# Folding a bias into the projected features with one-row matmuls, in a fused spectral and graph convolution

## The chip, the cores and the metric

The kernel runs on one core of one Trainium2 chip. The metric is the device time of one execution in microseconds, the median of several executions. The kernel before takes 633.59 us (three runs, 633.21 to 634.74).

## The reference

N = 4096 nodes, C = 128 channels, all in float32. `adj` is a 4096 x 4096 matrix that serves both as the eigenvectors of the first layer and as the graph of the second.

```python
def _L0_gnn_ref(x, evals, evecs, t):
    t_eff = jnp.clip(t[0], 1e-08, None)
    x_spec = jnp.einsum('nk,nc->kc', evecs, x)
    coefs = jnp.exp(-evals * t_eff)[:, None]
    return jnp.einsum('nk,kc->nc', evecs, coefs * x_spec)

def _L1_gnn_ref(inputs, adj, W, b):
    adj_hat = adj + jnp.eye(N, dtype=adj.dtype)
    deg = jnp.sum(adj_hat, axis=1, keepdims=True)
    adj_norm = adj_hat / deg
    pre_sup = inputs @ W
    return jnp.tanh(adj_norm @ pre_sup + b)

x = _layernorm(x + _L0_gnn_ref(x, evals, adj, t), axis=-1)
x = _layernorm(x + _L1_gnn_ref(x, adj, W, b), axis=-1)
```

Since `deg` is the row sum of `adj_hat`, the rows of `adj_hat / deg` sum to one. So `(adj_hat / deg) @ (inputs @ W) + b` equals `(adj_hat @ (inputs @ W + b)) / deg`.

## The kernel before

There are three stages, and the 64 MB of `adj` is streamed from HBM in the first and again, in parts, in the other two.

Stage 1 (to about 208 us) computes `x_spec`. TensorE multiplies in float32r, so each float32 operand is split into a high part (ScalarE, a copy that rounds) and a low part (VectorE or GpSimd, a subtraction), and each product is three matmuls: high by high, low by high, high by low. ScalarE's copies also sum the rows of `adj`, from which `deg` and its reciprocal `rdeg` come.

Stage 2 computes the spectral layer for eight groups of 512 rows. For each step of the order `STEP`, VectorE transposes a block of `adj` into `vt` (line 583), ScalarE rounds it into `hi` (line 447), GpSimd subtracts (line 399; on some steps VectorE, line 590), and TensorE multiplies (`product`, lines 741 to 747). Some steps (`whole`) skip the split and are multiplied as float32 (line 741). When group g has its spectral sum, `ending2` follows on all engines, spread over the next steps: the sum is transposed, x added, the rows normalised, transposed back (line 804) and projected. The projection is the part that the change touches on TensorE: four matmuls by `w_sb` at line 810 write `x1 @ W` in the layout rows by channels into the bank `acc2(g)`, and one at line 813 writes the same in the layout channels by rows into the bank `acc3(g, g)`; this is the identity's share of `adj_hat`. `xw_done` is then set; ScalarE rounds `acc2(g)` into `p_hi` (line 508) and, for four groups, copies half of it unsplit into `full` (line 507); VectorE makes `p_lo` (line 665). From then on these parts are multiplied by every block of `adj` that needs them, also inside stage 2, in the same steps as the spectral products.

Stage 3 (the visits marked `NG`, from about 500 us) finishes the graph sums of all groups from the remaining blocks. When a group's sum is complete, `ending3(row, since)` runs on all engines. `since` counts steps after the end of the sum, and each engine meets its own part when its own program gets to that position. ScalarE copies the sum (since 0, line 520), TensorE transposes it back (since 1, line 820, sets `sumT_done`), VectorE multiplies by `rdeg` and adds the bias with four instructions (since 2, line 676, sets `pre3`), ScalarE takes the tanh of all four parts at once (since 3, line 523), VectorE adds x (since 4, line 682) and makes the statistics (since 5, lines 641 to 650), GpSimd makes the inverse deviation (lines 389 to 393), and ScalarE normalises and issues the store (since 9, lines 487 and 527). The eight endings are known as rows 0 to 7, in order of time; rows 6 and 7 end eight steps apart.

The order of the work is fixed by the programs: every engine executes its list in order, and a wait holds everything behind it on that engine. VectorE is two steps ahead of ScalarE (`AHEAD`), TensorE three behind it (`LAG`); `vt`, `hi` and `lo` have six slots (`RING`), and VectorE's transpose waits until TensorE has left the slot. ScalarE also issues half of the loads of `adj` (line 320).

Of the kernel before, what the change touches and what calls it, by code (L numbers as in the profile page):

```python
# [27 lines left out]
def spectral_then_graph_conv(nc, x, adj, evals, t, W, b, out):  # L28
# [13 lines left out]
    ALU = mybir.AluOpType  # L42
    ACT = mybir.ActivationFunctionType

    P = 128
    N, C = x.shape
    assert C == P and N % (4 * P) == 0
    R = 4
    CW = 512
    NG = N // (R * P)  # L50
    NK = N // CW
    JB = CW // P
# [144 lines left out]
    with ctx:  # L197
        def sb(name, shape, dt=f32):
            return ctx.enter_context(nc.sbuf_tensor(name, shape, dt))
# [29 lines left out]
        full = sb("full", [P, NK - WHOLE_FROM, 2 * C])  # L229
        stage = sb("stage", [P, 2, CW])  # L230
        saves = sb("saves", [P, 2, CW])
        ident = sb("ident", [P, P])
        w_sb = sb("w_sb", [P, C])
        b_bc = sb("b_bc", [P, C])
# [6 lines left out]
        rdeg = sb("rdeg", [P, NG, R])  # L241
# [17 lines left out]
        def acc2(g):  # L259
            return ps[:, g % 2, :]  # L260

        def acc3(g, visit):
            return ps[:, bank3(g, visit), :]
# [4 lines left out]
        x_in = [sem("x_in_even"), sem("x_in_odd")]  # L268
        w_in, b_in, ev_in, t_in, deg_out, deg_in = map(sem, ("w_in", "b_in", "ev_in", "t_in", "deg_out", "deg_in"))
        stored = sem("stored")  # L270
        ident0, ident_ready, mhalf_ready, eps_ready = map(sem, ("ident0", "ident_ready", "mhalf_ready", "eps_ready"))
        negt_ready, ev_turned, evT_done, coef_ready = map(sem, ("negt_ready", "ev_turned", "evT_done", "coef_ready"))
        xhi_ready, x_ready = sem("xhi_ready"), sem("x_ready")
        hi1_ready, lo1_ready, pool_lo1_ready, mm1_done = map(sem, ("hi1_ready", "lo1_ready", "pool_lo1_ready", "mm1_done"))
# [4 lines left out]
            sem, ("acc_out", "accT_done", "h_ready", "st2", "mv2", "ag2", "ve2", "pw2", "rs2", "x1_ready"))  # L279
        x1T_done, x1T_ready, xw_done, phi_ready, p_ready, saved = map(  # L280
            sem, ("x1T_done", "x1T_ready", "xw_done", "phi_ready", "p_ready", "saved"))
        deg_s, sum3, sumT_done, pre3, tanh_ready, y_ready = map(
            sem, ("deg_s", "sum3", "sumT_done", "pre3", "tanh_ready", "y_ready"))
        st3, mv3, ag3, ve3, pw3, rs3, out_ready = map(sem, ("st3", "mv3", "ag3", "ve3", "pw3", "rs3", "out_ready"))

        def wait_lo1(eng, q):
# [81 lines left out]
        @blk.gpsimd  # L368
        def _(pool):
            nc.gpsimd.memset(ident[:, :], 0.0).then_inc(ident0, 1)  # L370
            pool.wait_ge(ident0, 1)
            nc.gpsimd.affine_select(out=ident[:, :], in_=ident[:, :], compare_op=ALU.not_equal, fill=1.0,
                                    base=0, pattern=[[-1, P]], channel_multiplier=1).then_inc(ident_ready, 1)
            nc.gpsimd.memset(mhalf[:, :], -0.5).then_inc(mhalf_ready, 1)
            nc.gpsimd.memset(eps_sb[:, :], EPS).then_inc(eps_ready, 1)
            pool.wait_ge(mhalf_ready, 1)
            pool.wait_ge(eps_ready, 1)

            for q in LATE_POOL:
                k, h = q // 2, q % 2  # L380
                pool.wait_ge(hi1_ready, PAIRS * LAST + (q + 1))
                nc.gpsimd.tensor_tensor(lo[:, q % RING1, :],  # L382
                                        raw[:, k, 2 * h:2 * h + 2, :].rearrange("p r n -> p (r n)"),
                                        hi[:, q % RING1, :].bitcast(f32), ALU.subtract).then_inc(pool_lo1_ready, 1)

            def inverse_deviation(par, n, mv_sem, ve_sem, pw_sem, rs_sem):

                pool.wait_ge(mv_sem, n + 1)
                nc.gpsimd.tensor_tensor(veps[:, par, :], mv[:, par, :, 1], eps_sb[:, :], ALU.add).then_inc(ve_sem, 1)
                pool.wait_ge(ve_sem, n + 1)  # L390
                nc.gpsimd.tensor_tensor(rstd[:, par, :], veps[:, par, :], mhalf[:, :], ALU.pow).then_inc(pw_sem, 1)  # L391
                pool.wait_ge(pw_sem, n + 1)
                nc.gpsimd.tensor_tensor(shift[:, par, :], neg_mean[:, par, :], rstd[:, par, :], ALU.mult)\
                    .then_inc(rs_sem, 1)

            for p in range(POSITIONS):
                if p < STEPS and not whole(p) and not on_vector(p):
                    pool.wait_ge(hi_ready, SPLIT_COUNT[p])
                    nc.gpsimd.tensor_tensor(lo[:, slot(p), :], vt[:, slot(p), :], hi[:, slot(p), :].bitcast(f32),  # L399
                                            ALU.subtract).then_inc(pool_lo_ready, 1)  # L400
                for g in range(NG):
                    if since2(p, g) == 4:
                        inverse_deviation(g % 2, g, mv2, ve2, pw2, rs2)
                for row in range(NG):
                    if since3(p, row) == 5:
                        inverse_deviation(row % 2, row, mv3, ve3, pw3, rs3)

        @blk.scalar
        def _(act):
# [102 lines left out]
            def ending3(row, since):  # L512
                g, par = ENDINGS[row], row % 2
                acc = acc3(g, NG)
                if since == 0:
                    act.wait_ge(mm_done, END3[g] + 1)
                    act.wait_ge(xw_done, NG)
                    if row >= 2:
                        act.wait_ge(sumT_done, row - 1)
                    nc.scalar.activation(stage[:, par, :], acc, ACT.Copy).then_inc(sum3, 1)  # L520
                if since == 3:
                    act.wait_ge(pre3, row + 1)
                    nc.scalar.activation(acc, acc, ACT.Tanh).then_inc(tanh_ready, 1)
                if since == 9:
                    normalise(acc, par, g, row, rs3, out_ready)
                    act.wait_ge(out_ready, row + 1)
                    act.dma_start(out_v[g // 2, g % 2], x_sb[:, g, :]).then_inc(stored, 16)
# [20 lines left out]
        def _(dve):  # L548
# [120 lines left out]
            def ending3(row, since):  # L669
                g, par = ENDINGS[row], row % 2  # L670
                acc = acc3(g, NG)
                if since == 2:
                    dve.wait_ge(sumT_done, row + 1)
                    dve.wait_ge(deg_in, 16 * NG)
                    for r in range(R):
                        last = nc.vector.scalar_tensor_tensor(
                            out=acc[:, r * C:(r + 1) * C], in0=acc[:, r * C:(r + 1) * C],
                            scalar=rdeg[:, g, r:r + 1], in1=b_bc[:, :], op0=ALU.mult, op1=ALU.add)
                    last.then_inc(pre3, 1)
                if since == 4:  # L680
                    dve.wait_ge(tanh_ready, row + 1)
                    nc.vector.tensor_tensor(acc, acc, x_sb[:, g, :], ALU.add).then_inc(y_ready, 1)
                if since == 5:
                    dve.wait_ge(y_ready, row + 1)
                    row_stats(acc, par, st3)
                    mean_and_var(par, row, st3, ag3, mv3)

            dve.wait_ge(b_in, 16)
            for p in range(AHEAD, POSITIONS):
                if p + AHEAD < STEPS:  # L690
                    turn_step(p + AHEAD)
# [10 lines left out]
        def _(pe):  # L702
# [92 lines left out]
            def ending2(g, since):  # L795
                if since == 1:
                    pe.wait_ge(acc_out, g + 1)
                    for r in range(R):
                        last = nc.tensor.transpose(acc2(g)[:, r * C:(r + 1) * C], spread(stage[:, 0, :], r), ident[:, :])
                    last.then_inc(accT_done, 1)  # L800
                if since == 8:
                    pe.wait_ge(x1_ready, g + 1)
                    for r in range(R):
                        last = nc.tensor.transpose(acc2(g)[:, r * P:(r + 1) * P], x_sb[:, g, r * C:(r + 1) * C],
                                                   ident[:, :])
                    last.then_inc(x1T_done, 1)
                if since == 10:
                    pe.wait_ge(x1T_ready, g + 1)
                    for m in range(JB):
                        nc.tensor.matmul(acc2(g)[:, m * C:(m + 1) * C], stage[:, 1, m * P:(m + 1) * P], w_sb[:, :],  # L810
                                         start=True, stop=True)

                    nc.tensor.matmul(acc3(g, g), w_sb[:, :], stage[:, 1, :].rearrange("c (m q i) -> c q m i", m=JB, q=QN),  # L813
                                     start=g == 0, stop=g == 0).then_inc(xw_done, 1)

            def ending3(row, since):
                if since == 1:
# [4 lines left out]
                    last.then_inc(sumT_done, 1)  # L822

            pe.wait_ge(w_in, 16)
            for p in range(AHEAD, POSITIONS):
                if 0 <= p - LAG < STEPS:
                    products(p - LAG)
                for g in range(NG):
                    ending2(g, since2(p, g))
                for row in range(NG):  # L830
                    ending3(row, since3(p, row))
# [23 lines left out]
```

## Time and profile before

| | before |
|---|---|
| median of three runs | 633.59 us |
| the profiled execution | 633.21 us |
| its span, first to last instruction | 631.4 us |
| TensorE matmul busy | 585.1 us (93%) |
| VectorE busy | 521.2 us (83%) |
| ScalarE busy | 398.1 us (63%) |
| GpSimd busy | 361.4 us (57%) |
| mean granted TensorE clock | 0.982 |

Busy time is given as a share of the span. The chain that ended last is found by going back from the last instruction, at each step to what released it. A float32 matmul stands as two records in the trace, each with its own weight load; a transpose or a float32r matmul as one. The duration of one record contains its latency: what a record costs TensorE in a stream is the distance between starts, which the chain shows.

### The profile page before, as it was taken

To read this page: it belongs to the slowest core of one execution; us is meant where nothing else is said; L and a number is where in the kernel's file an instruction comes from. 1 tells how busy PE (TensorE), PEld (TensorE's weight loads), DVE (VectorE), ACT (ScalarE), POOL (GpSimd) and SP (SyncE) were. 2 spreads that over 40 slices of the span, in tenths; PEclk is the share of its full clock that TensorE was granted. 3 is DMA by queue.
4 is the path that set the end of the run, shared out by engine and by line. 5 is a ranking of instruction groups with operands and counts; after the bars stand their busy time and mean duration, and the time that the engine had idled before them with its cause. 6 is when DMAs were issued, how large, how long until landed. Compare 5 with 4: busy or idle time off the path is not lost.

```text
span 631.4 us, 7997 instructions
## 1 busy us (share of the span) xinstructions
PE 585.1 (93%) x2450; PEld 447.5 (71%) x2450; DVE 521.2 (83%) x620; ACT 398.1 (63%) x859; POOL 361.4 (57%) x189
## 2 busy tenths in 40 slices
PE   2999999999996789999999999999999979989992
PEld 2888878778774456667888888888888856646561
DVE  3899889898887999698889989596776587988992
ACT  4899999999986644545565654545443454545552
POOL 0000000000131988877999999768886789875861
PEclk9999999999999799999999999999999989999997
DMA  8999999999999999999977899197995499999101
GB/s 277 388 387 387 387 387 387 387 387 387 387 329 329 275 301 263 284 274 260 317 222 199 246 299 310 50 269 198 249 247 134 135 348 328 348 271 323 47 18 50
DMA packets 141290, 174.68 MB, mean 277 GB/s; under 512 B 6852, under 2 KB 105412, under 8 KB 141256
## 3 DMA queue, kind: packets, MB, share of 16 engines
q1 hardware_dynamic: 88976, 121.68, 60.7%
q10 hardware_dynamic: 52280, 52.58, 30.3%
q8 instruction: 17, 0.28, 0.2%
q14 instruction: 17, 0.14, 0.1%
HBM read 172.13 MB, written 2.11 MB: 276 GB/s over the span
## 4 chain that ended last, share of the span: by engine, by line
PE 70%; DVE 8%; DMA 7%; POOL 5%; ACT 4%; issue 3%; ACTq 2%; SPq 0%; POOLq 0%; DVEq 0%
PE ps L745 13%; PE ps L747 13%; PE ps L746 13%; PE ps L721 7%; DMA raw<-in_adj_dram 7%; PE ps L722 7%; PE ps L723 7%; PE ps L741 6%; POOL lo L399 4%; DVE vt L583 4%; ACTq L320 2%; ACT hi L432 2%; PE ps L810 1%; PE ps L813 1%; POOL rstd L391 1%
## 5 line engine op out<-in xcount | busy, mean ns | idle before, releaser
L399 POOL TENSOR_TENSOR lo<-vt,hi 128x1024 fp32r<-128x1024 f32 x129 | 326.7, 2561 | 59.9 <-ACT hi L447 59.3
L583 DVE STREAM_TRANSPOSE vt<-raw 128x1024 f32<-128x1024 f32 x184 | 222.0, 1227 | 58.7 <-PE ps L747 48.3
L447 ACT ACTIVATE hi<-vt 128x1024 fp32r<-128x1024 f32 x163 | 169.9, 1061 | 115.2 <-DVE vt L583 99.2
L566 DVE TENSOR_TENSOR lo<-raw,hi 128x1024 fp32r<-128x1024 f32 x124 | 153.4, 1240 | 21.7 <-ACT hi L432 19.2
L432 ACT ACTIVATE hi<-raw 128x512 fp32r<-128x512 f32 x256 | 158.4, 622 | 13.2 <-PE ps L723 5.1
L382 POOL TENSOR_TENSOR lo<-raw,hi 128x1024 fp32r<-128x1024 f32 x4 | 10.7, 2679 | 180.5 <-ACT hi L432 180.5
L721 PE MATMUL ps<-hi,xg_hi 128*128 128x512 f32 x256 | 102.7, 401 | 8.0 <-DVE lo L566 6.8
L745 PE MATMUL ps<-hi,s_hi 128*128 128x512 f32 x232 | 99.4, 428 | 9.9 <-issue 5.2
L722 PE MATMUL ps<-lo,xg_hi 128*128 128x512 f32 x256 | 101.0, 394 | 0.0
L723 PE MATMUL ps<-hi,xg_lo 128*128 128x512 f32 x256 | 100.8, 394 | 0.0
L745 PE MATMUL ps<-hi,p_hi 128*128 128x512 f32 x206 | 88.7, 431 | 6.7 <-POOL lo L399 6.6
L747 PE MATMUL ps<-hi,s_lo 128*128 128x512 f32 x232 | 91.4, 394 | 0.0
L746 PE MATMUL ps<-lo,s_hi 128*128 128x512 f32 x232 | 91.2, 393 | 0.0
L747 PE MATMUL ps<-hi,p_lo 128*128 128x512 f32 x206 | 81.3, 395 | 0.0
L746 PE MATMUL ps<-lo,p_hi 128*128 128x512 f32 x206 | 81.1, 394 | 0.0
L741 PE MATMUL ps<-vt,full 128*128 128x512 f32 x148 | 69.6, 592 | 0.0
L590 DVE TENSOR_TENSOR lo<-vt,hi 128x1024 fp32r<-128x1024 f32 x34 | 64.0, 1884 | 3.3 <-ACT hi L447 3.3
L721 PEld LDWEIGHTS ps<-hi,xg_hi 128*128 128x128 f32 x256 | 48.7, 190 | 23.3 <-issue 5.7
L745 PEld LDWEIGHTS ps<-hi,s_hi 128*128 128x128 f32 x232 | 44.2, 190 | 25.9 <-issue 9.7
L723 PEld LDWEIGHTS ps<-hi,xg_lo 128*128 128x128 f32 x256 | 48.8, 191 | 10.5
L722 PEld LDWEIGHTS ps<-lo,xg_hi 128*128 128x128 f32 x256 | 48.8, 191 | 9.8
L745 PEld LDWEIGHTS ps<-hi,p_hi 128*128 128x128 f32 x206 | 39.2, 190 | 23.0 <-POOL lo L399 12.6
(63 smaller groups left out, 505.6 us busy)
## 6 DMA issues: line engine op xcount, KB each, us to landing
raw<-in_adj_dram SPq DMA_DIRECT2D x64, 1024.0 KB, 14.2
raw<-in_adj_dram SPq DMA_DIRECT2D x88, 512.0 KB, 9.6
raw<-in_adj_dram ACTq DMA_DIRECT2D x88, 512.0 KB, 11.4
late_raw<-in_adj_dram SPq DMA_DIRECT2D x8, 512.0 KB, 11.6
late_raw<-in_adj_dram ACTq DMA_DIRECT2D x8, 512.0 KB, 13.4
xn<-in_x_dram SPq DMA_DIRECT2D x8, 256.0 KB, 12.3
x_sb<-in_x_dram SPq DMA_DIRECT2D x8, 256.0 KB, 13.7
out_dram<-x_sb ACTq DMA_DIRECT2D x8, 256.0 KB, 2.9
```

What stands on the lines that cost most here:

```text
L399: nc.gpsimd.tensor_tensor(lo[:, slot(p), :], vt[:, slot(p), :], hi[:, slot(p), :].bitcast(f32), ALU.subtract).then_inc(pool_lo_ready, 1)
L432: last = nc.scalar.activation(hi[:, q % RING1, (r % 2) * CW:(r % 2 + 1) * CW], raw[:, k, r, :], ACT.Copy, accum_out=rsum[:, v, r * NK + k: ...
L447: nc.scalar.activation(hi[:, slot(s), :], vt[:, slot(s), :], ACT.Copy).then_inc(hi_ready, 1)
L566: nc.vector.tensor_tensor(lo[:, q % RING1, :], raw[:, k, 2 * h:2 * h + 2, :].rearrange("p r n -> p (r n)"), hi[:, q % RING1, :].bitcast(f3 ...
L583: nc.vector.transpose(vt[:, slot(s), :].rearrange("p (m a i) -> p m a i", m=2, a=RB), load_buffer(st.load).rearrange("p (a m e i) -> p e m ...
L721: nc.tensor.matmul(ps[:, k, :], xh, ah, start=first and r == 0, stop=False)
L722: nc.tensor.matmul(ps[:, k, :], xh, al, start=False, stop=False)
L723: last = nc.tensor.matmul(ps[:, k, :], xl, ah, start=False, stop=final and r == R - 1)
L741: return nc.tensor.matmul(out_t, full[:, STEP[s].unit - WHOLE_FROM, jj * C:(jj + 1) * C], vt[:, slot(s), jj * CW:(jj + 1) * CW], start=sta ...
L745: nc.tensor.matmul(out_t, vh, ah, start=start, stop=False)
L746: nc.tensor.matmul(out_t, vh, al, start=False, stop=False)
L747: return nc.tensor.matmul(out_t, vl, ah, start=False, stop=stop)
```

## The change

The bias is added where the features are projected. After each of the four matmuls of line 810, a matmul with a single row of contraction (`ones` as the stationary operand, the bias as the moving one) adds the bias to the same 128 columns of `acc2(g)`. After the matmul of line 813, four such matmuls (the bias as the stationary operand, `ones` as the moving one) add it to `acc3(g, g)`. `xw_done` is set by the last. In stage 3, VectorE's four instructions at since 2 are gone, with `pre3`; ScalarE waits for `sumT_done` and takes the tanh in four instructions of 128 columns, each with `rdeg` as its scale. VectorE's wait for the bias ahead of stage 2 moves to TensorE, and GpSimd fills `ones` at the start.

```diff
+        ones = sb("ones", [1, P])
...
+            nc.gpsimd.memset(ones[:, :], 1.0).then_inc(ones_ready, 1)
...
                 if since == 3:
-                    act.wait_ge(pre3, row + 1)
-                    nc.scalar.activation(acc, acc, ACT.Tanh).then_inc(tanh_ready, 1)
+                    act.wait_ge(sumT_done, row + 1)
+                    act.wait_ge(deg_in, 16 * NG)
+                    for r in range(R):
+                        last = nc.scalar.activation(acc[:, r * C:(r + 1) * C], acc[:, r * C:(r + 1) * C], ACT.Tanh,
+                                                    scale=rdeg[:, g, r:r + 1])
+                    last.then_inc(tanh_ready, 1)
...
-                if since == 2:
-                    dve.wait_ge(sumT_done, row + 1)
-                    dve.wait_ge(deg_in, 16 * NG)
-                    for r in range(R):
-                        last = nc.vector.scalar_tensor_tensor(
-                            out=acc[:, r * C:(r + 1) * C], in0=acc[:, r * C:(r + 1) * C],
-                            scalar=rdeg[:, g, r:r + 1], in1=b_bc[:, :], op0=ALU.mult, op1=ALU.add)
-                    last.then_inc(pre3, 1)
...
-            dve.wait_ge(b_in, 16)
...
                     for m in range(JB):
-                        nc.tensor.matmul(acc2(g)[:, m * C:(m + 1) * C], stage[:, 1, m * P:(m + 1) * P], w_sb[:, :],
-                                         start=True, stop=True)
+                        out_t = acc2(g)[:, m * C:(m + 1) * C]
+                        nc.tensor.matmul(out_t, stage[:, 1, m * P:(m + 1) * P], w_sb[:, :], start=True, stop=False)
+                        nc.tensor.matmul(out_t, ones[:, :], b_bc[:1, :], start=False, stop=True)
 
                     nc.tensor.matmul(acc3(g, g), w_sb[:, :], stage[:, 1, :].rearrange("c (m q i) -> c q m i", m=JB, q=QN),
-                                     start=g == 0, stop=g == 0).then_inc(xw_done, 1)
+                                     start=g == 0, stop=False)
+                    for m in range(JB):
+                        last = nc.tensor.matmul(acc3(g, g)[:, m * P:(m + 1) * P], b_bc[:1, :], ones[:, :],
+                                                start=False, stop=g == 0 and m == JB - 1)
+                    last.then_inc(xw_done, 1)
...
             pe.wait_ge(w_in, 16)
+            pe.wait_ge(b_in, 16)
+            pe.wait_ge(ones_ready, 1)
```

## Rows read from the trace of the kernel before

**Rows 1.** The page, parts 1 and 4: busy time, and the chain by engine.
```profile
PE 585.1 (93%) x2450; PEld 447.5 (71%) x2450; DVE 521.2 (83%) x620; ACT 398.1 (63%) x859; POOL 361.4 (57%) x189
PE 70%; DVE 8%; DMA 7%; POOL 5%; ACT 4%; issue 3%; ACTq 2%; SPq 0%; POOLq 0%; DVEq 0%
```
**Rows 2.** Busy time in stretches: start:end, length, PE, PEld, DVE, ACT, POOL, clock, DMA, GB/s.
```profile
290.00:330.00 40.00, 40.00 (x183) 32.80 (x182) 35.19 (x36) 23.70 (x32) 36.95 (x18) 1.00 1.01 271
...
440.00:490.00 50.00, 50.00 (x228) 41.22 (x227) 34.37 (x34) 23.06 (x31) 37.48 (x17) 1.00 0.82 208
...
526.00:560.00 34.00, 33.41 (x123) 21.93 (x121) 30.70 (x49) 16.93 (x23) 30.51 (x19) 1.00 1.11 316
560.00:590.00 30.00, 27.36 (x93) 16.43 (x92) 26.69 (x47) 14.99 (x24) 20.56 (x14) 1.00 0.93 266
```
**Rows 3.** The chain in order of time, at groups 0 and 7: start, us, what.
```profile
256.53 0.89 PE ps L810 x8
257.42 0.86 PE ps L813 x2
...
524.31 0.89 PE ps L810 x8
525.20 0.86 PE ps L813 x2
```
**Rows 4.** One line each, 810 and 707: duration in ns min/median/max, first and last start.
```profile
L810 PE MATMUL ps<-w_sb,stage x64: 270/275/275, 256.4 to 524.9; 128*128 128x128 f32 x64
...
L707 PEld LDWEIGHTS ps<-ident,ev_v x8: 175/219/219, 5.6 to 6.3; 4*128 4x128 f32 x8
```
**Rows 5.** TensorE's timeline, transposes between products at 271 us.
```profile
271.42 0.63 PE L799 MATMUL ps<-ident,stage 128*128 128x128 f32 x4
271.81 0.48 PE L745 MATMUL ps<-hi,s_hi 128*128 128x512 f32 x1
```
**Rows 6.** The chain from 549 to 591 us.
```profile
550.93 1.02 DVE ps L676 x4
...
561.35 0.50 PE ps L745
561.86 0.24 PE ps L746
...
565.58 2.61 ACTq L320
...
572.20 1.09 DVE ps L676 x4
...
579.75 1.09 DVE ps L676 x4
...
590.25 0.50 PE ps L745
```
**Rows 7.** Groups of instructions by line: count, busy us, mean ns, idle before.
```profile
L487 ACT ACTIVATE x_sb<-ps,shift,rstd 128x128 f32<-128x128 f32 x64 | 23.9, 454 | 4.2 <-POOL shift L393 4.0
...
L676 DVE SCALAR_TENSOR_TENSOR ps<-ps,rdeg,b_bc 128x128 f32<-128x128 f32 x32 | 8.8, 342 | 4.4 <-PE ps L820 4.4
...
L523 ACT ACTIVATE ps<-ps 128x512 f32<-128x512 f32 x8 | 4.7, 582 | 15.6 <-DVE ps L676 15.6
```
**Rows 8.** The timeline of the last ending: start, us, engine, line, idle before.
```profile
619.97 1.50 ACT L487 ACTIVATE x_sb<-ps,shift,rstd 128x128 f32<-128x128 f32 x4
620.13 0.56 PEld L820 LDWEIGHTS ps<-ident,stage 128*128 128x128 f32 x4 [1.51 <-ACT stage L520]
620.13 0.75 PE L820 MATMUL ps<-ident,stage 128*128 128x128 f32 x4 [0.69 <-ACT stage L520]
620.92 1.13 DVE L676 SCALAR_TENSOR_TENSOR ps<-ps,rdeg,b_bc 128x128 f32<-128x128 f32 x4 [4.39 <-PE ps L820]
621.51 0.55 ACTq L527 DMA_DIRECT2D out_dram<-x_sb  x1
622.10 0.58 ACT L523 ACTIVATE ps<-ps 128x512 f32<-128x512 f32 x1 [0.62 <-DVE ps L676]
622.72 0.70 DVE L682 TENSOR_TENSOR ps<-ps,x_sb 128x512 f32<-128x512 f32 x1 [0.66 <-ACT ps L523]
```

More of the change, by code:

```diff
@@ L270, in spectral_then_graph_conv @@
         stored = sem("stored")
-        ident0, ident_ready, mhalf_ready, eps_ready = map(sem, ("ident0", "ident_ready", "mhalf_ready", "eps_ready"))
+        ident0, ident_ready, mhalf_ready, eps_ready, ones_ready = map(
+            sem, ("ident0", "ident_ready", "mhalf_ready", "eps_ready", "ones_ready"))
         negt_ready, ev_turned, evT_done, coef_ready = map(sem, ("negt_ready", "ev_turned", "evT_done", "coef_ready"))
@@ L281, in spectral_then_graph_conv @@
             sem, ("x1T_done", "x1T_ready", "xw_done", "phi_ready", "p_ready", "saved"))
-        deg_s, sum3, sumT_done, pre3, tanh_ready, y_ready = map(
-            sem, ("deg_s", "sum3", "sumT_done", "pre3", "tanh_ready", "y_ready"))
+        deg_s, sum3, sumT_done, tanh_ready, y_ready = map(
+            sem, ("deg_s", "sum3", "sumT_done", "tanh_ready", "y_ready"))
         st3, mv3, ag3, ve3, pw3, rs3, out_ready = map(sem, ("st3", "mv3", "ag3", "ve3", "pw3", "rs3", "out_ready"))
```

## The prediction, made before the run

> **What bounds the kernel now.** I read the busy shares first, then the chain of waits, then busy time by stretch. TensorE is busy 93% of the span and carries 70% of the chain; VectorE has 83% but only 8% of the chain [rows 1]. An average over stages doesn't say where an added matmul costs its full price, so the stretches matter more: from 290 to 500 us TensorE is busy without a gap, 40.00 us of 40.00 in the first stretch of it and 50.00 of 50.00 in a later one [rows 2]. The projections of groups 2 to 6 lie in there. For the others the chain decides: the eight records of line 810 and the two of line 813 are pieces of the chain at group 0 and at group 7 [rows 3], and so they are at each of the six groups between (eight places in all). Whatever is put between line 810 and `xw_done` lengthens a path that has no slack. Only from about 545 to 590 us, and in the last 12 us, does the chain leave TensorE for longer, and there VectorE's line 676, which the change removes, stands on it [rows 6].
>
> **Added on TensorE.** Per group there are eight float32 matmuls of 128 columns: four into `acc2(g)`, four into `acc3(g, g)`. A float32 matmul is two records, as 64 records for 32 matmuls at line 810 show [rows 4]. In the chain eight such records take 0.89 us, 0.111 each; their own 275 ns is latency that overlaps [rows 3, 4]. That row has 128 rows of contraction and the new matmuls have one. Does one row make them cheaper? The nearest row is the set of small transposes at line 707, whose weight loads have 4 partitions and 128 columns: they start from 5.6 to 6.3 us, eight of them, so 0.1 us apart, at the start of the kernel, with no discount for 4 rows that I can see [rows 4]. So I take the full 0.111 us. Eight groups by 16 records by 0.111 us is 14.2 us, 1.78 us a group. Bounds: below, one row costs nothing, 0; above, the price of changing between one row and 128.
>
> That price: within a group the stream changes between 128 rows and one row ten times (into `ones` and out again four times, and once in and out around the four of `acc3`). No row shows such a change. Changes between kinds of matmul that are there are cheap: four transposes between products at 271.42 are followed by the next product 0.39 us later [rows 5], which is even under four times 0.111. A TensorE that has run dry is the other end: at 561.35 its first product takes 0.50 us of the chain instead of 0.24, 0.26 more [rows 6]. Eighty changes cost between 0 and 20.8 us. I take 0, by the nearest row, and keep the other end for a rival.
>
> The Trainium skill speaks to both. Its page "TensorE: Matmul & The Clock Gate", section "LDWEIGHTS (loading the stationary operand)", says that a weight load's time goes by its columns and not by its rows of contraction; by that rule, the 0.111 us stands. Its page "TensorEngine Tiling (Array Packing)", section "Key Properties", says that a change of tiling mode drains TensorE; if a one-row operand is run as such a mode, the sum would lie near the upper end. No row of this trace shows which holds here.
>
> **Does anything hide the 14.2 us?** What waits for `xw_done` is ScalarE's rounding into `p_hi`, with the `hi` copies of later steps behind it, then VectorE's `p_lo`, then TensorE's products that need it. All of these come later by what TensorE itself is late, so the wait costs nothing extra and hides nothing. Groups 0 to 7 cost their full 1.78 us. What can give time back is the idle time of TensorE later: 0.59 us of 34 from 526 to 560 and 2.64 us of 30 from 560 to 590 [rows 2], 3.2 us in all. From 590 to 619 the chain is almost solid TensorE.
>
> **Removed on VectorE.** 32 instructions, 8.8 us of VectorE's time [rows 7]. On the chain stand three of the eight sets before 590 us: 1.02, 1.09 and 1.09 us [rows 6]; the others lie beside TensorE's products (row 7's set is priced below). The gain is not 3.2 us. The set at 550.93 feeds the statistics, then GpSimd's inverse deviation, behind which GpSimd's next `lo` waits, then TensorE at 561.35. With it gone, this comes 1.0 us earlier. But after it the chain goes through ScalarE's issue of a load at 565.58 that takes 2.61 us [rows 6] while the DMA engines are saturated [rows 2]; that one is released by earlier transfers and not by VectorE. It partly gives back what group 7 added, since the transfers in flight don't start later by those 1.78 us; I estimate the delay carried past 568 us at 13.2 us, 1.0 less than 14.2, whichever of the two causes it. The sets at 572.20 and 579.75 feed the wait at 590.25, and there TensorE's small remaining gaps are worth about 1.0 us. Together I take 2.0 us back. Bounds: 0 back, if six slots of the ring simply let VectorE wait longer, and 3.2 back, all of TensorE's idle time.
>
> **Moved on ScalarE.** One instruction of 512 columns, 0.58 us, becomes four of 128 columns. The nearest row is line 487, four instructions of 128 columns out of the same memory, with a scale per partition: 1.50 us a set [rows 8]. So each ending costs ScalarE 0.92 us more, 7.4 us in all. In seven of the eight endings this lies in time when ScalarE sat waiting: it waited 15.6 us for line 676 at the eight tanhs [rows 7], and its share is 63% [rows 1]. In the last ending nothing covers it. There one would expect to gain the 1.13 us of line 676, with the tanh starting when the transposes end at 620.88. It won't: ScalarE normalises row 6 until 621.47 and issues its store from 621.51 to 622.06, both ahead of the tanh in its program, and the tanh starts at 622.10 [rows 8]. Line 676 had just ended at 622.05, so its removal uncovers ScalarE's own work. The tanh starts at the same distance as now and takes 1.50 instead of 0.58 us: the tail is 0.9 us longer. Bounds: 1.0 us shorter, were the order on ScalarE no limit and the four cheap, to 1.2 us longer.
>
> The fill of `ones` and TensorE's two new waits cost nothing: the bias is issued in the first microseconds, and TensorE comes to these waits at about 208 us.
>
> **The sum.** The profiled execution took 633.21 us, 1.8 us more than its span of 631.4. 633.2 + 14.2 - 2.0 + 0.9 = 646.3. The median of the runs is 0.4 us above that execution, so against it I say 646.5 us, 2.0% slower. The likeliest case's own range is 643 to 650.
>
> **Rivals.**
> 1. Every change between one row and 128 rows makes TensorE run dry. For it: nothing in this trace bounds the price, and one isolated start costs 0.26 us. Against it: changes between the kinds that do occur are free [rows 5]. At the full 0.26 us it is 633.2 + 14.2 + 20.8 - 1.1, 667 us; at half of it 657. It decides from 0.05 us a change. Chance 24%, 10% of it above 660.
> 2. The one-row matmuls overlap others or are shorter. At half the price, 7.1 us, the time is 639. Against it is line 707, whose 4-row loads get no discount. Chance 10% for 633 to 642.
> 3. Not slower: the new matmuls are nearly free. Place: the 128 new records between line 810 and `xw_done`; price: with 3.2 us of idle time given back and 0.9 us lost at the end, there are 2.3 us to spend, 0.018 us a record. Below that the time is at or under 633.2, and 631 at nothing. Only if a record with one row hid wholly behind its neighbours would this hold; the chain has no such record of 128 columns. Chance 4%.
> 4. It does what it says but VectorE was the hidden bound: then all 3.2 us come back and the tail gains 1.0, 643. This is the low end of the forecast's case.
>
> **How the numbers follow.** Forecast's case (643 to 650) 62%, rival 1 24%, rival 2 10%, rival 3 4%. The range from 641 to 660 leaves out 10% above and about as much below. A change under 0.3%, 1.9 us, could not be told from none. Slower by more than that: 96%; within it 2%; faster 2%.
>
> **What would show it.** Right: some 128 new matmul records whose starts are 0.111 us apart, so the ten pieces of group 2 to 6 in the chain become 26 and take 3.5 us instead of 1.75; stretches of TensorE without a gap as now; TensorE's busy time up by about 14 us; ScalarE's tanh at the last ending starting right after the store's issue, four in 1.5 us. Wrong: starts in the new stretch more than 0.15 us apart (rival 1) or under 0.06 (rivals 2 and 3); a tanh that starts right after the transposes; TensorE's idle time after 545 us unchanged.

## The result

The changed kernel takes 675.18 us (median of four executions, 666.05 to 681.46), against 633.91 us for the kernel before in the same comparison. The ratio to before is 1.057, 95% interval 1.046 to 1.068. Ratios here and below leave out executions more than 1.5% above the fastest of the same kernel, here those of 676.32 and 681.46 us and, of the kernel before beside the first four experiments, one of 1209.72 us. It is slower, as forecast, but by three times as much: the forecast was 646.5 us, with a range up to 660. Measured again it took 672.39 us, 1.0541 (1.0497 to 1.0585) of before.

Its executions differ much more than those of before (633.21 to 634.74), and they order themselves by the mean granted TensorE clock: 666.05 us at 0.976, 667.65 at 0.974 (the profiled one), 674.04 at 0.964, 676.32 at 0.961, 681.46 at 0.952.

The page of the changed kernel: busy time, and the granted clock in 40 slices.

```profile
PE 619.1 (93%) x2578; PEld 469.7 (71%) x2578; DVE 510.2 (77%) x588; ACT 400.9 (60%) x883; POOL 360.7 (54%) x190
PEclk9999999999995999999979999799999999999997
```

TensorE has the expected 128 more records, but 34 us more of busy time and not 14 [rows 1]. Its share is 93% as before: the share doesn't tell that anything became slower. Slices that were at 9 in stage 2 show a 7.

The chain of the changed kernel at group 0, and below it at group 2, as start, us, what. In the changed kernel line 809 is the projection (810 before), 810 the one-row matmul behind it, 812 the second bank's projection (813 before), 815 its four one-row matmuls, 739 and 743 to 745 the products.

```profile
257.60 0.23 PE ps L745
257.83 0.22 PE ps L809 x2
258.05 0.41 PE ps L810 x2
258.46 0.42 PE ps L809 x2
258.88 0.41 PE ps L810 x2
...
260.54 0.41 PE ps L810 x2
260.95 1.05 PE ps L812 x2
262.01 1.08 PE ps L815 x8
263.09 1.06 PE ps L739 x2
...
337.18 1.39 PE ps L812 x2
338.57 2.00 PE ps L815 x8
340.57 0.72 PE ps L743
341.30 0.43 PE ps L744
...
344.71 0.24 PE ps L743
344.95 0.23 PE ps L744
```

A pair of records costs 0.22 us where the stream keeps its kind, the first pair of line 809 for example, and 0.41 or 0.42 wherever it changes between 128 rows and one. Line 812 takes 1.05 instead of 0.86 [rows 3], and line 815 takes 1.08 for eight records, which is 8 x 0.111 and one more 0.19. So a one-row record costs what a full one does, and each change adds 0.19 us, ten times a group: the block from line 809 to the next products, with the change into these, takes 5.5 us and not 1.75 [rows 3] or the predicted 3.5.

At group 2 there is more: from the middle of line 812 the pieces double, 2.00 for line 815 and 0.43 for products that otherwise take 0.23, until 344.7 us. TensorE runs there at 1.2 GHz instead of 2.4. The stretches show it as granted clock (the eighth column; 1.00 is 2.4 GHz, 0.50 is 1.2):

```profile
290.00:330.00 40.00, 40.00 (x177) 31.41 (x176) 29.81 (x32) 21.23 (x25) 32.91 (x15) 1.00 1.07 271
330.00:360.00 30.00, 29.80 (x123) 23.07 (x122) 21.27 (x17) 12.62 (x17) 23.81 (x10) 0.89 0.48 130
...
405.00:440.00 35.00, 35.00 (x146) 27.41 (x145) 18.25 (x15) 13.87 (x22) 23.53 (x11) 0.90 0.38 106
...
560.00:600.00 40.00, 39.35 (x148) 26.08 (x148) 32.20 (x44) 20.30 (x34) 33.67 (x20) 1.00 1.11 304
```

TensorE counts as busy all through both spells of low clock (in the stretch from 330 us it waits 0.20 us, after 355 us, when the clock is back); only the clock tells. They cost 0.11 x 30 and 0.10 x 35, 6.8 us in this execution. Both begin in a group's block of projections and added matmuls, those of groups 2 and 4.

Weight loads of the same block, in the timeline (start, us):

```profile
257.44 0.42 PEld L809 LDWEIGHTS ps<-w_sb,stage 128*128 128x128 f32 x2
257.66 0.38 PE L809 MATMUL ps<-w_sb,stage 128*128 128x128 f32 x2
257.98 0.29 PEld L810 LDWEIGHTS ps<-b_bc,ones 1*128 1x128 f32 x2
257.98 0.48 PE L810 MATMUL ps<-b_bc,ones 1*128 1x128 f32 x2
258.39 0.30 PEld L809 LDWEIGHTS ps<-w_sb,stage 128*128 128x128 f32 x2
```

The load of line 809 at 257.44 is 0.22 us ahead of its matmul, while a product still runs. The load for the one-row matmul is recorded together with its matmul at 257.98, and so is the next load of line 809, at 258.39, which comes behind a one-row matmul. A load takes 0.18 to 0.19 us, which is what a change costs. That the load is taken ahead in the one case and not in the other is read from these starts; what in the engine decides it, they don't show.

### The profile page after: what moved, and what is told of

The parts are those of the page before. It is cut to its first block, busy times and chain, and to the rows that moved or that the text cites. A ratio compares the mean times of both kernels' runs of the same rounds, so it can differ in the third digit from the quotient of the medians.

```text
span 665.9 us, 8247 instructions
## 1 busy us (share of the span) xinstructions
PE 619.1 (93%) x2578; PEld 469.7 (71%) x2578; DVE 510.2 (77%) x588; ACT 400.9 (60%) x883; POOL 360.7 (54%) x190
## 4 chain that ended last, share of the span: by engine, by line
PE 68%; DMA 8%; DVE 7%; ACT 6%; POOL 5%; issue 3%; SPq 1%; ACTq 1%; POOLq 0%; DVEq 0%
PE ps L743 13%; PE ps L745 13%; PE ps L744 13%; DMA raw<-in_adj_dram 8%; PE ps L739 8%; PE ps L719 4%; ACT hi L435 4%; PE ps L720 4%; PE ps L721 4%; POOL lo L402 3%; DVE vt L590 3%; PE ps L810 2%; PE ps L809 2%; PE ps L815 2%; PE ps L812 1%
## 5 line engine op out<-in xcount | busy, mean ns | idle before, releaser
L597 DVE TENSOR_TENSOR lo<-vt,hi 128x1024 fp32r<-128x1024 f32 x34 | 60.4, 1776 | 1.6 <-ACT hi L450 1.6
## 6 DMA issues: line engine op xcount, KB each, us to landing
raw<-in_adj_dram SPq DMA_DIRECT2D x64, 1024.0 KB, 14.2
```

## The experiments

**Is it the change of row count?** The same matmuls with 128 rows:

```diff
-        ones = sb("ones", [1, P])
+        ones = sb("ones", [P, P])          # ones in row 0, zeros below
...
-    nc.tensor.matmul(out_t, ones[:, :], b_bc[:1, :], start=False, stop=True)
+    nc.tensor.matmul(out_t, ones[:128, :], b_bc[:128, :], start=False, stop=True)
...
-    last = nc.tensor.matmul(acc3(g, g)[:, m * P:(m + 1) * P], b_bc[:1, :], ones[:, :],
+    last = nc.tensor.matmul(acc3(g, g)[:, m * P:(m + 1) * P], b_bc[:128, :], ones[:128, :],
```

> The same 64 added float32 matmuls, but with 128 rows of contraction: the ones become a 128 x 128 tile with ones in row 0 and zeros below, and all 128 rows of the bias tile are read. Theory A (each change between one row and 128 rows costs TensorE 0.19 us, ten changes a group, and the thinly used stretch lets the granted clock fall in some executions): the changes are gone, eight records cost 0.89 us, so 633.6 + 14.2 - 2.9 (idle time given back) + 0.6 (last ending) = 645.5 us, with a granted clock of 0.98 and executions within 0.3% of each other. Rival B (the added matmuls are slow for another reason, such as adding at once onto the columns just written): it stays at 666 us or more.

Measured: 645.86 us (645.46 to 647.46), 1.0184 (1.0157 to 1.0211) of before. Theory A holds to 0.4 us, and rival B falls: the adds follow onto the same columns as in the changed kernel. Its chain at group 0:

```profile
257.19 0.22 PE ps L811 x2
257.41 0.22 PE ps L812 x2
...
258.97 0.86 PE ps L814 x2
259.83 0.89 PE ps L817 x8
260.72 1.73 PE ps L741 x4
```

**One row, but two changes a group.** The projections of both banks first, then all eight one-row matmuls (only the first projection has `start=True`; the result is right):

```diff
-    nc.tensor.matmul(out_t, stage[:, 1, m * P:(m + 1) * P], w_sb[:, :], start=True, stop=False)
-    nc.tensor.matmul(out_t, ones[:, :], b_bc[:1, :], start=False, stop=True)
+    nc.tensor.matmul(out_t, stage[:, 1, m * P:(m + 1) * P], w_sb[:, :], start=m == 0, stop=False)
...
+    for m in range(JB):
+        nc.tensor.matmul(acc2(g)[:, m * C:(m + 1) * C], ones[:, :], b_bc[:1, :], start=False, stop=m == JB - 1)
```

> One-row matmuls as in the changed kernel, but all eight of a group behind the projections of both banks: two changes of row count a group instead of ten. Theory A: 8 x 8 x 0.19 = 12.2 us less than the changed kernel, and fewer clock spells: the changed kernel without its two spells (7.5 us) would be at about 660 us, so 648 to 651 us. Rival B (one-row matmuls are slow by themselves): no change from 666 to 681 us.

Measured: 652.77 us (652.13 to 657.07), 1.0309 (1.0263 to 1.0356). The chain shows the two changes, one in the first eight records and one in the products behind (1.93 instead of 1.73):

```profile
256.95 0.89 PE ps L808 x8
257.84 0.86 PE ps L811 x2
258.70 1.08 PE ps L814 x8
259.79 0.89 PE ps L817 x8
260.68 1.93 PE ps L739 x4
```

16 changes at 0.19 are 3.0 us over the run with 128 rows, 648.9 us. The rest is clock: the profiled execution has spells at 290 to 300 us and at 545 to 550 us, worth 3.4 us together. My 648 to 651 was too low because I took these to go with the slow pairs; one-row matmuls in a row bring them too.

**The part on VectorE and ScalarE alone.** The changed kernel with the matmuls of the kernel before at the projections, so that the bias is left out:

```diff
-    nc.tensor.matmul(out_t, ones[:, :], b_bc[:1, :], start=False, stop=True)
...
-    for m in range(JB):
-        last = nc.tensor.matmul(acc3(g, g)[:, m * P:(m + 1) * P], b_bc[:1, :], ones[:, :], ...
```

> The changed kernel without any of the added matmuls (the bias is left out of the result); VectorE's four instructions are gone and ScalarE takes four scaled tanhs per ending. Theory: this gives back TensorE's idle time of some 2.9 us and loses 0.6 us at the last ending: 631.3 us. Rival (the gain is taken by ScalarE's longer tanhs and by the loads): 634 us.

Measured: 631.47 us (631.12 to 632.84), 0.9961 (0.9938 to 0.9984) of before: a gain of 2.5 us by the ratio. Taking work off VectorE is worth this much and no more. TensorE is busy 39.95 of 40 us from 560 to 600 us in this run (before, 27.36 of 30 us from 560 to 590 [rows 2]), so what VectorE's instructions held up is gone:

```profile
560.00:600.00 40.00, 39.95 (x135) 24.24 (x134) 37.00 (x58) 23.38 (x45) 31.47 (x21) 1.00 0.66 209
```

**The matmuls alone.** The kernel before, with the added matmuls of the changed one:

```diff
+    nc.tensor.matmul(out_t, ones[:, :], b_bc[:1, :], start=False, stop=True)
...
+    for m in range(JB):
+        last = nc.tensor.matmul(acc3(g, g)[:, m * P:(m + 1) * P], b_bc[:1, :], ones[:, :], ...
```

> The kernel before with only the added one-row matmuls (the bias is counted twice in the result); stage 3 as before. Theory A: 8 x (1.78 + 1.9) = 29.8 us over before, 663.4 us, plus up to 20 us of clock spells that vary from execution to execution, so 664 to 684 us. If the two parts of the change add up, it is some 2 us above the changed kernel at equal clock. Rival: the slow and varying times come from stage 3 and this one is steady at 648 us.

Measured: 675.47 us (674.42 to 677.39), at clocks of 0.961 to 0.968. The whole loss lies in the matmuls, and the clock falls with them alone too (spells from about 265, 299 and 470 us). Against the changed kernel at the same clock, this can only be compared roughly (a spell moves either by more than the 2.5 us in question).

**What counts as a change?** 64 rows, then 96, then 32, by the same edit as with 128:

```diff
-    nc.tensor.matmul(out_t, ones[:128, :], b_bc[:128, :], start=False, stop=True)
+    nc.tensor.matmul(out_t, ones[:64, :], b_bc[:64, :], start=False, stop=True)
```

> As the run with 128 rows, but the added matmuls read 64 rows (ones in row 0, zeros below). Theory A1 (a weight load is not taken ahead past a matmul of another row layout, whatever the number of rows): 0.19 us at each of ten changes a group, as with one row, so 645.9 + 8 x 10 x 0.19 = 661 us at the clock of the 128-row run, with clock spells on top if these come from the slowed stretch. Rival A2 (the price is only for one row, or goes by the rows used): 646 to 653 us.

Measured: 661.39 us (660.7 to 661.65), as expected to 0.4 us. All four executions are at a clock of 0.984. The chain has the price of the changed kernel, and the stretch of the profiled execution has the full clock:

```profile
258.07 0.41 PE ps L812 x2
258.49 0.42 PE ps L811 x2
```

```profile
220.00:570.00 350.00, 339.73 (x1472) 260.64 (x1472) 257.26 (x271) 164.79 (x219) 274.47 (x128) 1.00 0.86 226
```

> The same with 96 rows. Theory A1a (what counts is a layout in the array that is smaller than the whole, and 96 rows take the whole): 645.9 us, 0.22 us for each pair of records. Theory A1b (any other number of rows counts): 661 us or more, as with 64 rows.

Measured: 646.95 us (645.55 to 648.46), and 0.22 us a pair: 96 rows are no change against 128. What costs is a matmul of 64 rows or fewer next to one of 128, by the four row counts below 128 that were tried (96, 64, one, and 32 below).

```profile
258.01 0.22 PE ps L812 x2
258.23 0.22 PE ps L811 x2
```

The weight loads go with the price. With 96 rows, as with 128, a load starts 0.11 us ahead of its matmul; with 64 rows both are recorded at 258.00, as with one row. The lines with 96 rows:

```profile
258.18 0.30 PEld L812 LDWEIGHTS ps<-b_bc,ones 96*128 96x128 f32 x2
258.29 0.39 PE L812 MATMUL ps<-b_bc,ones 96*128 96x128 f32 x2
```

> As the runs with 128, 96 and 64 rows, with 32 rows (ones in row 0, zeros below). The price of the ten changes a group should be as with 64 rows: 661 us at an unchanged clock. Open is what makes the clock fall with one row and not with 64. Theory C1 (the fewer rows carry operands, the sooner the chip takes the stretch for an idle one, and 32 rows are few enough): 666 us or more and a mean clock under 0.978. Theory C2 (only a layout of one row does it, or 32 rows are enough activity): 661 us, clock 0.984, within 0.3% from execution to execution.

Measured: 664.35 us (663.77 to 666.21), at clocks of 0.977 to 0.982. It is 1.0477 (1.0453 to 1.0501) of before, against 1.0428 (1.0405 to 1.0451) with 64 rows: 3 us more, which is neither C1's 666 us nor C2's 661. The profiled execution has one spell inside stage 2. It begins in group 4's block:

```profile
420.00:425.00 5.00, 5.00 (x18) 3.02 (x18) 1.06 (x1) 0.00 (x0) 0.00 (x0) 0.69 0.00 0
425.00:430.00 5.00, 5.00 (x16) 3.88 (x16) 0.00 (x0) 2.76 (x4) 2.53 (x2) 0.63 0.00 0
```

**The changed kernel again, in the same comparison as 32 rows:**

> The changed kernel as it is, on the same chip as the run with 32 rows. Theory: 661 us plus half of the time that its clock spells last; executions that differ by 5 us and more, ordered by their mean granted clock.

Measured: 672.39 us (665.59 to 678.21), at clocks of 0.972, 0.968, 0.967 and 0.960, in the order of the times from the shortest. One row loses more clock than 32 rows do: that is C1 in kind, though its number for 32 rows missed. With one row the profiled execution has spells at groups 0, 1, 3 and 4 (these lines are from its last two):

```profile
380.00:385.00 5.00, 5.00 (x15) 3.55 (x14) 0.00 (x0) 2.05 (x3) 0.59 (x2) 0.50 0.80 170
...
430.00:435.00 5.00, 5.00 (x15) 3.27 (x14) 0.00 (x0) 1.77 (x4) 0.00 (x0) 0.50 0.00 0
```

Number of rows against time: 128 and 96, 646 and 647 us; 64, 661 us; 32, 664 us; one, 666 to 681 us. The step from 96 to 64 is the price of the changes. Those below 64 are clock: 64 and fewer rows have the same pairs of 0.41 us. Added up over stretches of 5 us between 220 us and the end of TensorE's work, the clock lost is worth 13.7 us in the profiled execution with one row (673.96 us) and 3.4 us in the one with 32 rows (666.21), which leaves 660 and 663 us, near the 661 of 64 rows. Which groups get a spell differs from execution to execution. Between 220 and 500 us, no profiled execution with added matmuls of 64 or more rows has a spell, nor has the kernel before. Near the end of stage 2, where TensorE also waits, the kernel before has one (0.66 at 510 to 515 us). There is only one profiled execution with 64 rows, so that these never lose the clock isn't shown, nor is the reason why fewer rows do.

**A cheaper fold.** The two banks get their bias in other ways:

```diff
-    nc.tensor.matmul(out_t, ones[:, :], b_bc[:1, :], start=False, stop=True)     # four a group
+    nc.tensor.matmul(acc2(g), sel[:, :], bias[:, :].rearrange("k (a c) -> k a c", a=1).to_broadcast([P, JB, C]),
+                     start=True, stop=False)                                     # one, ahead of the projections
...
-    nc.scalar.activation(stage[:, par, :], acc, ACT.Copy).then_inc(sum3, 1)
+    nc.scalar.activation(stage[:, par, :], acc, ACT.Identity, bias=b_col[:, 0:1]).then_inc(sum3, 1)
```

`sel` and `bias` are float32r tiles of 128 rows: ones in rows 0 and 32, and there the high and the low part of the bias. `b_col` is the bias with one channel a partition, loaded from HBM.

> The fold with its price taken down. The 128-column matmuls of one row are replaced: into the rows-by-channels bank goes one float32r matmul of 128 rows and 512 columns (high part of the bias in row 0, low part in row 32, the rest zeros), ahead of the projections; the identity's share of the bias is added by ScalarE as a per-channel bias in its copy of the finished sum, so the other bank gets none. Theory: 8 x 0.23 = 1.9 us over the run that has no added matmuls (631.5 us), 633.3 us, with no change of row count and a clock of 0.98. Rival (the bias operand's repeated columns or the longer ScalarE form cost more): 635 us or more.

Measured: 634.45 us (633.04 to 640.91, ten executions), 1.0011 (0.9985 to 1.0038) of before. The median is 1.1 us over the theory and below the rival's 635 us; the best executions are where expected, and the profiled one, 639.71 us, isn't. There a load of `adj` landed late, at 265 us, and stands in the chain for 17.86 us. No profile of the runs above has a load of over 3 us in its chain after 215 us; that of the run below has one again. The first line is from this run, the second from the next:

```profile
247.38 17.86 DMA raw<-in_adj_dram
...
246.84 17.00 DMA raw<-in_adj_dram
```

**And the last ending in another order on ScalarE:**

```diff
-                if since == 9:
+                if since == (12 if row == NG - 2 else 9):
                     normalise(acc, par, g, row, rs3, out_ready)
```

> The same, and ScalarE normalises and stores the last row but one after the last tanh instead of ahead of it. Theory (the last tanh waits for ScalarE's own normalise and store issue, not for TensorE's transposes): it starts some 1.2 us earlier against the end of TensorE's work, so 1.2 us less than the run before, 632.1 us. Rival (something else ends at the same time): no difference.

Measured: 634.53 us (631.73 to 647.95, ten executions), 1.0 (0.9971 to 1.0029). By the median, the expectation missed. That median is of executions from 631.73 us up, some late as in the run before, so it can't tell 1.2 us. The mechanism is in the timeline: the tanh (line 549) now starts as the transposes end, 1.53 us after the start of line 544's copy, where in the run before it started 2.76 us after it. The profiled execution's span ends 11.4 us after that copy's start instead of 12.6:

```profile
622.59 0.69 ACT L544 ACTIVATE stage<-ps,b_col 128x512 f32<-128x512 f32 x1 [5.27 <-PE ps L760]
623.33 0.75 PE L841 MATMUL ps<-ident,stage 128*128 128x128 f32 x4 [0.78 <-ACT stage L544]
624.12 1.12 ACT L549 ACTIVATE ps<-ps,rdeg 128x128 f32<-128x128 f32 x4 [0.84 <-PE ps L841]
```

**Without the load of the bias as a column:**

```diff
-            act.dma_start(b_col[:, :], b.rearrange("(c o) -> c o", o=1)).then_inc(bcol_in, 16)
...
+            nc.gpsimd.tensor_tensor(stage[:, 1, C:2 * C], b_bc[:, :], ident[:, :], ALU.mult).then_inc(diag_ready, 1)
...
+            nc.vector.tensor_reduce(b_col[:, :], stage[:, 1, C:2 * C], mybir.AxisListType.X, ALU.add).then_inc(bcol_in, 16)
```

> The cheap fold with the last row but one behind the last tanh, and without the load of the bias as a column (128 packets of 4 bytes): GpSimd multiplies the bias tile by the identity and VectorE sums its rows in stage 1. Theory (that load is what made single executions of the two runs before late, through the loads that follow on its queue): 632.1 us, steady, 0.3% under the kernel before. Rival (the lateness has nothing to do with it, as the load is over at 11 us): a median of 634 us with single executions up to 648 us, as before.

Measured: 631.7 us (630.04 to 638.9, twelve executions), 0.9972 (0.995 to 0.9995) of before. This version is faster than the changed kernel by some 40 us and than the one before by 0.3%, at the edge of what can be told. One of twelve executions is above 636 us, against seven of twenty in the two runs with the load and none of 36 of the kernel before beside these runs; and the late landing of 17 us is in both profiles with the load and not in this one. That fits the theory and doesn't show it: the load is over by about 11 us, the late loads of `adj` are issued at 247 us, no row connects them, and the runs with the load were on another chip than this one.

## Why the prediction was wrong

By its own steps, the changed kernel's profiled execution of 667.65 us and the runs say:

- **What bounds the kernel.** Right for the projections. But the chain leaves TensorE for longer not only from about 545 us on: before, TensorE is busy 10.63 of 15 us from 505 to 520 us too, and it waits around 252 and 283 us. The changed kernel waits there as long or longer, so these waits hid nothing.
- **Where the matmuls stand.** Right. All eight groups' blocks are in the chain, with nothing to hide them; the run of the matmuls alone is as slow as the whole change.
- **128 records at 0.111 us, 14.2 us.** Right. With 128 rows, and so without any changes, the total was 645.86 us; the forecast was 646.5 us (its own terms add up to 646.7). With one row, eight records in a row without a change take 0.89 us as well (line 817 of the grouped run).
- **Eighty changes of row count at 0: this is the step that failed.** The measured price is 0.19 us each, 15.4 us in all (661.39 with 64 rows less 645.86 with 128 rows is 15.5). I had bounded it between 0 and 0.26 us [rows 5, 6] and took the end whose row was nearest in form, transposes among products. The 0.39 us read there is a little short, as the chain gives such a set 0.47 us (in the kernel before: `306.69 0.47 PE ps L799 x4`); that still leaves next to nothing for its two changes. But those all have 128 rows, so that row said nothing on the dispute. Neither did line 707's [rows 4], whose loads have 4 rows throughout. With both ends equally unlike the case, the middle (10 us, 657 us in all) would have been the better value, and the range should have reached to the upper end's sum of 667; the median of 675.18 would still have lain outside, for the clock. Rival 1 had the place and the kind of the cost, with 24%. That its 667 us is next to the profiled 667.65 is luck: it has 20.8 us for the changes, and they cost 15.4, with 6.8 of clock.

  The Trainium skill's page "TensorEngine Tiling (Array Packing)", section "Key Properties", says that a change of tiling mode drains TensorE. The traces agree in so far as a change to 64 rows or fewer costs 0.19 us, as long as one weight load, and one to 96 rows nothing; that these matmuls run in another mode, no run here shows. The Trainium skill's page "TensorE: Matmul & The Clock Gate", section "LDWEIGHTS (loading the stationary operand)", says that the rows of contraction don't matter to the time of a weight load. The trace agrees to some 6 ns: a one-row load takes 181 to 184 ns at line 810, a full one 186 to 189 at line 809.
- **The clock: a term that the sum didn't have.** 5 to 20 us. TensorE's clock fell in single groups, during or after the one-row matmuls, and came back 3 to 10 us later. In this execution the two spells cost 6.8 us together, and such spells are what scatters the times. The kernel before had full clock from 220 to 510 us and I took that as given for a changed stream.
- **Time given back by VectorE, 2.0 us within 0 to 3.2.** Right in kind, low in size. TensorE's idle time from the last projections to the end of its work fell from 3.5 us (3.2 of them in [rows 2]) to 0.65. The part alone gave 2.5 us net of a longer tail. I took less than all of it because I read ScalarE's issue at 565.58 us as released by earlier transfers; with VectorE's four instructions gone, in the part alone, that issue is no longer in the chain, which from 561.23 to 600 us is TensorE's work alone.
- **The last ending, 0.9 us longer.** The mechanism is right, the size was off. I said that the tanh would not start when the transposes end, but behind ScalarE's normalise and store issue. So it does:

```profile
653.33 0.60 ACT L523 ACTIVATE stage<-ps 128x512 f32<-128x512 f32 x1 [5.29 <-PE ps L739]
653.83 1.50 ACT L490 ACTIVATE x_sb<-ps,shift,rstd 128x128 f32<-128x128 f32 x4
...
653.98 0.74 PE L823 MATMUL ps<-ident,stage 128*128 128x128 f32 x4 [0.69 <-ACT stage L523]
655.36 0.55 ACTq L534 DMA_DIRECT2D out_dram<-x_sb  x1
656.01 1.12 ACT L528 ACTIVATE ps<-ps,rdeg 128x128 f32<-128x128 f32 x4 [0.68 <-ACT x_sb L490]
```

The transposes ended at 654.72, the tanh started at 656.01, 2.68 us after the start of ScalarE's copy, where before it was 2.62 [rows 8]. The four tanhs take 1.12 us and not the 1.50 of line 487's four. Those have a bias per partition as well as a scale, and also another function and another destination. In the cheaper fold a bias per partition made ScalarE's copy of 512 columns 0.09 us longer; four times that is 0.36 of the 0.38 us between the two sets, so the bias is the likely cause, but no run changes it alone. So the tail is 0.54 us longer by the tanh, where I had 0.92. The run in the other order, with its tanh 1.23 us nearer and its end 1.2 us nearer, shows that nothing else ended at the same time.

The sum with the measured terms: 633.2 + 14.2 + 15.4 + 6.8 - 2.9 + 0.6 = 667.3 us, beside 667.65 measured. Smaller differences lie under this and in part cancel: a spell of low clock at 510 us that the kernel before has (1.7 us), 1.5 us more of TensorE's idle time at the end of stage 2, and a first projection that starts 1.3 us later, before any added matmul.

## What to carry to other kernels

A bias by a one-row matmul costs as much as a full one of its columns, and more where it stands between full ones: pad the operand with zero rows to all 128 (96 did as well), or group such matmuls, before counting the fold as cheap. In a stretch where TensorE never waits, anything added there is paid in full, so first ask whether another engine's pass over the data can carry it; here ScalarE's copy took half of the bias for 0.09 us an ending (0.69 us instead of 0.60). And where a price has no row of its kind, the range has to span both bounds, however near one of them looks.

## What the runs showed of the hardware

- A change between float32 matmuls of 128 rows and ones of 64, 32 or one row costs 0.19 us each way; between 96 and 128 rows, nothing.
- A TensorE that is busy without a gap can still lose its clock: the granted clock fell to 1.2 GHz at two to four of the eight groups in the profiled executions with one-row matmuls, at one in stage 2 with 32 rows, at none with 64 rows (one profiled execution each). Which groups are hit varies, and with it the time, by up to 15 us from one execution to the next.
- Four ScalarE tanhs of 128 columns with a scale per partition, in place, take 1.12 us; the four of the normalisation, with a scale and a bias per partition and written to `x_sb`, 1.50 us.
